# Mamba scan in a decoder layer: the output projection and the z projection stand in other units of the scan

### What does this kernel compute?

```python
def _L0_attn_ref(x, in_proj_w, conv_w, conv_b, x_proj_w, dt_proj_w, dt_proj_b, A_log, D, out_proj_w):
    ...                                      # 512 inner channels, 16 states each
    xz = jnp.einsum('bld,ed->ble', x, in_proj_w)
    xi, z = jnp.split(xz, 2, axis=-1)
    ...
    deltaA = jnp.exp(delta[..., None] * A)
    deltaBu = delta[..., None] * Bm[:, :, None, :] * xc[..., None]

    def step(h, inp):
        a, bu, c = inp
        h = a * h + bu
        y = jnp.einsum('bdn,bn->bd', h, c)
        return (h, y)
    ...
    y = y + xc * D
    y = y * _silu(z)
    return jnp.einsum('bld,ed->ble', y, out_proj_w)

x = _layernorm(x + _L0_attn_ref(x, ...), axis=-1)
```

### Which lines change?

The tables of units are replaced; no operation is added or taken away. `ADDED`, `ASIDE` and all functions stay as they are. The output projections move from units 3, 5, 7, 9 to 2, 5, 8, 10, the z projections from 10, 16, 21, 26 to 13, 18, 24, 29, the silu from 13, 18, 24, 29 to 15, 20, 26, 31, the gate from 15, 20, 25 to 17, 22, 28 (the fourth stays in unit 1 of the next batch), and the norm from 20, 21, 23, 26 to 21, 23, 24, 28. The residual and the row statistics follow the output projections at one and two units' distance, as before.

```diff
-        OUT = range(3, 3 + 2 * TT, 2)
-        Z_AT = (10, 16, 21, 26)
-        SILU_AT = (13, 18, 24, 29)
+        OUT = (2, 5, 8, 10)
+        Z_AT = (13, 18, 24, 29)
+        SILU_AT = (15, 20, 26, 31)
         ASIDE = [c * NQ + q for c in range(IC) for q in (1, 4)]
         ADDED = [v for u in range(1, UNITS + 1) for v in (u - 1, u - 3) if (v == u - 3) == (v in ASIDE) and v >= 0]
         assert sorted(ADDED) == list(range(UNITS))
         AFTER = 3
-        MEANS_AT, SCALE_AT, NORM_AT = 13, 18, (20, 21, 23, 26)
-        GATE_AT = (15, 20, 25)
+        MEANS_AT, SCALE_AT, NORM_AT = 13, 18, (21, 23, 24, 28)
+        GATE_AT = (17, 22, 28)
```

### What did one profiled run look like?

How to read it: one execution, slowest core, us unless ns; L and a number is a source line. 1 busy time by engine, 2 the same in 40 slices (tenths; PEclk the granted TensorE clock), 3 DMA queues, 4 the chain that set the end, 5 groups by cost and what they waited for, 6 DMA issues and landing times.

```text
span 1424.0 us, 18613 instructions
## 1 busy us (share of the span) xinstructions
PE 1142.2 (80%) x5634; PEld 642.8 (45%) x5675; DVE 905.8 (64%) x1414; ACT 683.5 (48%) x1190; POOL 595.1 (42%) x334
## 2 busy tenths in 40 slices
PE   6754178788787888788999999999930999999990
PEld 1211033243243333353344444444520999999980
DVE  4888799989989989957666666665140332233325
ACT  2555456546546645714565555566420344343422
POOL 1111698978987988933213022000036111111112
PEclk8888599999998999998999999999965999999995
DMA  5700210200300300056323243110682111111105
GB/s 171 202 1 1 76 62 31 88 16 1 118 0 15 118 0 15 0 165 208 108 88 117 67 146 109 36 46 1 223 309 96 34 37 37 37 37 37 37 23 181
DMA packets 65921, 110.05 MB, mean 77 GB/s; under 512 B 7970, under 2 KB 48866, under 8 KB 63554
## 3 DMA queue, kind: packets, MB, share of 16 engines
q1 hardware_dynamic: 60602, 98.01, 21.1%
q0 software_dynamic: 3408, 9.33, 1.8%
q10 hardware_dynamic: 1856, 2.03, 0.4%
HBM read 80.06 MB, written 31.58 MB: 78 GB/s over the span
## 4 chain that ended last, share of the span: by engine, by line
PE 52%; POOL 14%; issue 12%; DVE 8%; DMA 1%; ACT 1%; ACTq 0%; POOLq 0%; DVEq 0%; SPq 0%
PE bank L1022 10%; POOL arena L1334 9%; PE bank L1033 9%; PE bank L843 5%; PE bank L831 4%; PE bank L856 4%; PE bank L747 4%; PE bank L845 3%; POOL sorted_x L1409 2%; PE bank L814 2%; PE bank L798 2%; DVE arena L1548 2%; DVE arena L1506 2%; PE bank L870 1%; POOL arena L1327 1%
## 5 line engine op out<-in xcount | busy, mean ns | idle before, releaser
L1334 POOL TENSOR_TENSOR arena<-arena 128x1024 f32<-128x1024 f32 x128 | 297.3, 2354 | 2.5 <-POOL arena L1327 2.2
L1506 DVE TENSOR_TENSOR_SCAN arena<-bank,arena 128x1024 f32<-128x1024 f32 x128 | 290.7, 2281 | 9.3 <-ACT bank L1142 8.6
L747 PE MATMUL bank<-arena,cst 128*128 128x512 f32 x512 | 250.6, 624 | 2.3 <-DVE arena L1530 1.9
L1584 DVE CUSTOM_DVE_ANT_0 arena<-bank,arena 128x512 bf16<-128x512 f32 x256 | 174.4, 691 | 113.5 <-PE bank L831 111.3
L1142 ACT ACTIVATE bank<-arena 128x511 f32 (+1 forms) x256 | 166.0, 681 | 145.9 <-DVE arena L1506 145.7
L1190 ACT ACTIVATE arena<-bank 128x512 f32<-128x512 f32 x256 | 152.2, 597 | 140.9 <-PE bank L845 110.4
L1264 ACT ACTIVATE arena<-bank,arena 128x128 f32<-128x128 f32 x312 | 89.1, 369 | 179.1 <-PE bank L1022 179.1
L723 PE MATMUL bank<-arena,onehot 96*128 (+1 forms) x256 | 82.1, 404 | 112.4 <-DVE arena L1548 97.5
L1415 POOL DMA_INDIRECT results<-arena,place_of x39 | 53.7, 1378 | 238.3 <-DVE arena L1775 238.3
L747 PEld LDWEIGHTS bank<-arena,cst 128*128 128x128 f32 x512 | 101.6, 200 | 104.6 <-issue 85.3
L1022 PE MATMUL bank<-arena 128*128 128x128 f32 x1248 | 147.6, 277 | 0.1
(11 more groups left out here) (181 smaller groups left out, 1518.9 us busy)
## 6 DMA issues: line engine op xcount, KB each, us to landing
arena<-b_rows SPq DMA_DIRECT2D x16, 1024.0 KB, 4.7
arena<-in_we SPq DMA_DIRECT2D x16, 1024.0 KB, 12.9
arena<-oper SPq DMA_DIRECT2D x31, 448.0 KB, 4.9
oper<-arena SPq DMA_DIRECT2D x84, 128.0 KB, 1.8
arena<-sorted_x SPq DMA_DIRECT2D x39, 128.5 KB
arena<-in_mask SPq DMA_DIRECT2D x4, 1024.0 KB, 6.2
arena<-in_maskT SPq DMA_DIRECT2D x4, 1024.0 KB, 5.5
arena<-results SPq DMA_DIRECT2D x8, 512.0 KB, 7.5
```

The lines of the kernel that those rows point to most:

```text
L747: last = nc.tensor.matmul(ybank, ident, hs[:, u % RH, j, :], start=q == 0 and j == 0, stop=q == NQ - 1 and j == QN - 1)
L1334: nc.gpsimd.tensor_tensor(hs[:, u % RH], dx[:, c % 2:c % 2 + 1, :].broadcast_to([P, QN, L]), Ball[:, q * QN:(q + 1) * QN, :], ALU.mult).th ...
L1506: nc.vector.tensor_tensor_scan(h, banks[:, u % RA * QN * L:(u % RA + 1) * QN * L], h, 0.0, ALU.mult, ALU.add).then_inc(scan_done, 1)
L1584: nc.vector.tensor_tensor_reduce(junk[:, m % 2, :], bank[m % 2][:, :], mq[:, k // G % 2, t, :], -1.0, 3e38, ALU.add, ALU.min, negm[:, k % ...
```

### How long did it take before?

| | |
|---|---|
| time, median of 3 | 1423.42 us |
| profiled execution | 1425.82 us, span 1424.0 us |
| mean granted TensorE clock | 0.917 |
| TensorE (PE) busy | 1142.2 us (80%) |
| VectorE (DVE) busy | 905.8 us (64%) |
| ScalarE (ACT) busy | 683.5 us (48%) |
| GpSimd (POOL) busy | 595.1 us (42%) |
| scans, DVE L1506 | 128, mean 2281 ns |
| products with C, DVE L1548 | 96 from 169.7 to 613.1 us, mean 1204 ns |
| products on GpSimd, L1340 | 32, mean 2354 ns |

### What did the forecast say?

VectorE sets the pace in the scan, delayed where TensorE's in-order queue is late; 18 of 23.6 us of waits should go, ScalarE's 4.6 us stay: 1423.4 - 18 = 1405 us, range 1396 to 1416 us.

### What happened to the run time?

Faster: a run takes 1.2% less time than it did.

The kernel after takes 1407.79 us (median of 4 runs, 1404.94 to 1410.19), the kernel before on the same chip 1424.16 us: a ratio of 0.988, 95% interval 0.9861 to 0.99, about 16.4 us less. The forecast was 1405 us, 1396 to 1416.

The account below looks back on a forecast made before the run.

Parts of the forecast that it names:

- The sum: VectorE's waits for TensorE in the scan, 23.6 us together; about three quarters, 18 us, should go.
- C waits: In the scan, VectorE's waits for C from TensorE: 17.8 us of the 23.6 us, of which about three quarters should go.
- the residuals and the skip products in the scan: VectorE's waits in the scan for the output projection, 3.9 us, and for added states, 1.9 us, within the 23.6 us.
- the pattern of z in unit 16 and silu in unit 18: Unit 24 with silu at 26 repeats the pattern of 16 and 18, so the 4.6 us of waits for ScalarE stay.
- unit 7: Before the change, a projection stood in this unit, which adds two states; no separate size given.
- unit 10: Before the change, counted among the four projection units (5, 10, 21, 26) that add no states; no separate size given.
- the wait of 1.64 us before the product of unit 5: 3.60 us of TensorE additions plus 1.89 us of output projection, against about 3.3 us between products, cause this wait.
- the order of silu and copy of C: On ScalarE, silu's order after the copy of C at units 14 and 19 is now better; no size given.
- The other side: Silu, two units behind z, comes late with its dA, some 1.1 us more for three z per batch: about 1430 us; slower 0.04.
- slow restarts of TensorE: Units 21 and 26 leave TensorE idle, so it restarts slowly and the C waits stay; part of the about 1430 us case.

### Why was the prediction right, and where it was not?

The time is inside the range that was given (1396 to 1416 us, 1405 as the likeliest; measured 1407.8 against 1424.2 before, ratio 0.988), and the main cause is the one that was named. In the scan VectorE sets the pace, TensorE works through its queue in order, and a projection in the wrong place makes the spreading of C late (TensorE spreads C over the partitions into the bank `Cp`, from which VectorE's product reads it). That was the measured outcome's main cause: with the four output projections alone put back into units 3, 5, 7, 9 the kernel took 1421.4 us and the last three batches 337.9 us in place of 326.6, 11.3 us of the 16.8 that the change had gained there; with the first z projection moved from unit 10 to 13 in the kernel before, and its silu with it, they took 336.8 in place of 343.4 us, 6.6 us. Output projections, first z and its silu together, with the other three z left where they were, gave 325.9 us and a ratio of 0.9888, as much as the whole change. Which moves would bring it the prediction had partly wrong, so a part of the good forecast is luck, as the next paragraphs say.

The Trainium skill states the same order ("PSUM — Partial Sum Buffer", section Engine vs sequencer instructions): weight loads may be pulled ahead, matmuls start and end in program order. The trace agrees: in the kernel before a z projection stood 2.43 us for a residual, and the matmuls of C behind it, for which `Cp` was free from about 429.0 us (third batch), started at 431.69, behind the projection.

**The sum.** 18 us of VectorE's waits for TensorE were to go: three quarters of 23.6. Of the C waits (17.8 us from 180 us on) 8.6 went, about half; of those before the residuals and the skip products in the scan (3.9 and 1.9 us) all did. This makes 14.4 us, 61% of the 23.6. The sum had no term for two other gains: 2.1 us in the three batches are in VectorE's busy time, as instructions that do not wait overlap a little with the one before, and 1.1 us lie behind the scan, which the change does not touch. So the total came out nearer than its largest term, and that is luck. The term that was mis-sized is the C waits: after the change 0.26, 1.11 to 1.57 and 0.77 us per batch are left in units 21, 29 and 31, and of these the one at unit 29 grew, from 0.26 us. The prediction did expect the pattern of z in unit 16 and silu in unit 18 to be repeated at 24 and 26, and left its wait for ScalarE in the sum, but it left out the C wait that follows three units behind the silu: 1.11, 1.34 and 0.19 us at unit 21 before, 1.11, 1.42 and 1.57 us at unit 29 after.

**Which units are dear.** The prediction named unit 7, which adds two states, as the bad place before, and counted unit 10 among the good ones since it adds none. Both were wrong. With the third and fourth output projection alone back in units 7 and 9 the three batches lost 1.0 us (2.6 us of waits came back at these units, others shrank); with the first alone back in unit 3, which adds a single state, 4.6 us (6.2 us of waits came back). The prediction explained the wait of 1.64 us before the product of unit 5 by a unit that takes 3.60 us of additions and a projection of 1.89 us more. These rows of TensorE in the kernel before (third batch), the projection of unit 3 and C for unit 5, show the order:

```profile
401.83 2.71 PE L755 MATMUL bank<-arena 128*128 128x256 f32 x8
...
408.25 0.60 PE L723 MATMUL bank<-arena,onehot 96*128 x2
```

The projection of 1.89 us starts at 408.69, in unit 5, behind the C that the product waits for, and cannot delay it. The one that does is the projection of unit 3, 2.71 us at the lower clock. The residual waits for it; then VectorE has 2.6 us of work, residual and scan, to the product, and TensorE more than 4, C for unit 4, the 3.60 us of additions of unit 4 and C for unit 5. Behind unit 7 comes unit 8, where VectorE has a skip product of 0.75 us and a residual to do besides, and TensorE catches up. Unit 10 is free of additions but not of a dependency: the bank of the first z was still held by the fourth residual, which VectorE reaches only after the product of unit 10. So the projection missed the idle time in which it would have fitted and ran when C for unit 11 was due, and the product of unit 11 waited, up to 1.84 us. The prediction had no reason by which moving the first z from 10 to 13 would gain anything, so these 3.7 us in three batches are luck. The number of additions in the unit is not enough; what stands behind the projection, and what it must itself wait for, decide.

**ScalarE.** The prediction held that the order of silu and copy of C gets better at units 14 and 19, and put no price on it. It has one in the kernel before: moving the first two silus behind those copies, with nothing else changed, gave 1415.7 us (ratio 0.9932) and took 4.3 us off the three batches, 3.7 us of it at the waits behind the silus. It is a second cause beside the first and overlaps with it, since the wait of up to 0.88 us at unit 13 goes too when the first z and its silu move. In the whole change the better order at 19 was paid back at the third silu, now one unit ahead of its copy in unit 27: with the second silu still one unit ahead of its copy, and the third three units, the time was that of the whole change. That the wait for the third silu would stay, as unit 24 repeats unit 16, was right: 1.15 us per batch before, 1.19 after.

**The other side.** Silu only two units behind z was the way in which it would become slower. It did not: VectorE's waits for ScalarE in the same stretch went from 4.6 to 5.1 us. Of the slow restarts of TensorE that were feared at units 21 and 26, none shows at 21 (C for unit 22 takes 0.61 us). The one behind unit 26, after idle times of 2.07 and 1.89 us, brings the 1.11 to 1.57 us at unit 29; it stood behind unit 18 in the kernel before.

Not settled: why the kernel with the silus moved alone measured 9.8 us under the one before while its profile shows 4.3 us in the scan, and what the third silu behind the copy of C in unit 27 would bring on top of the new places, which was not run.

### What carries over to other kernels?

Where an engine works through one queue in order, as TensorE did here, side work is placed by three questions: what stands right behind it, how much slack has the engine that waits for that, and does the side work itself wait for something that comes late. The last one is easily missed where the side work shares a PSUM bank with an earlier reader: an idle slot is no free slot if its buffer is not free. Move one item at a time on the chip before all: here the last three z could stay where they were without a loss that can be seen, and, in another run, the third and fourth output projection with a loss of about 1 us in the scan. Both together were not run.

### What did the runs show of the hardware?

The granted clock of TensorE fell here after idle time and made small waits grow. In the kernel before TensorE stood for 3.68 us before C for unit 3 of the third batch, since unit 2 had no work:

```profile
397.59 1.03 PE L723 MATMUL bank<-arena,onehot 96*128 x2 [3.68 <-DVE arena L1548]
398.42 3.62 PE L747 MATMUL bank<-arena,cst 128*128 128x512 f32 x4
401.83 2.71 PE L755 MATMUL bank<-arena 128*128 128x256 f32 x8
```

The same additions take 1.88 us and the same projection 1.89 at full clock. The residual behind it waited 1.64 us in this batch and 0.43 us in the second, where the slow stretch ended sooner (additions 3.26 us, projection 2.25). With the first output projection in unit 2 the idle time is split into 0.44 and 1.25 us. The stretches of the windows view show both (us; us, busy of PE, PEld, DVE, ACT, POOL with counts; PEclk, DMA share, GB/s), before:

```profile
395.00:405.00 10.00, 7.41 (x17) 4.30 (x18) 8.36 (x6) 2.66 (x5) 6.94 (x4) 0.66 0.00 0
```

after, once for the corresponding stretch and once for TensorE's part in units 27 and 28 of the same batch:

```profile
387.00:400.00 13.00, 10.33 (x34) 5.12 (x33) 13.00 (x11) 6.22 (x9) 12.23 (x6) 1.00 0.00 0
...
472.00:480.00 8.00, 7.93 (x14) 3.40 (x15) 8.00 (x6) 4.22 (x7) 8.00 (x4) 0.62 0.34 131
```

A clock of 0.66 means that part of the stretch ran at 1.2 GHz and not at 2.4. Over the last three batches it was 0.94, 0.93 and 0.95 before and 0.97 in each after. The slow stretch of the kernel after lies behind two idle times of 2.07 and 1.89 us, and the wait of 1.42 us at unit 29 follows it. With the silus alone moved an idle time of 2.88 us stood in the place of such a pair, and the additions behind it took 1.88 us, the full clock. The Trainium skill says ("TensorE: Matmul & The Clock Gate", section What's actually happening) that the gate is set by how busy the engine has been; the trace agrees in this order of events.
